# A fused attention and expert kernel on one core: products in runs of three, three and two pairs over two steps, and four scatters at four places

### Which function is being tuned?

```
x = x + 0.5 * ffn(layernorm(x))
x = x + attn(layernorm(x))          # 16 heads of width 8, 4 k/v heads, rotary positions, softmax
x = x + 0.5 * ffn(layernorm(x))

def ffn(x):
    x = x + msa(layernorm(x) * ln1_w + ln1_b)     # 16 heads of width 8, softmax(q k / sqrt(8)) v, w_proj
    y = layernorm(x) * ln2_w + ln2_b
    return x + the MLP (128 -> 512 -> 128, gelu) of the one expert of 8 whose gate is largest, per token
```

### What was edited?

On TensorE, two steps are now written as one function, `two_steps`. The eight pairs come in runs of three, three and two. Between them stand products of three, three and two quarters of 128 queries each, and they lie up to one and a half steps behind their scores. The group of the even step moves behind the second run and its products. `Plan` writes the order of the banks to match: four maxima and two more, the group, the last two. ScalarE does copy_out and its group after the sixth exponential of two steps (TURNS = 5) for the fourth. VectorE does three takes, its group, norms and choices, then the fourth take. On POOL, a batch's four scatters, which stood together at k = 1, are now issued one at k = 1, one at k = 2 and two at k = 3 (the first of these ahead of the norm, the other at the end of the group's work). The stages and the amount of work are as before.

```
         for n in range(self.last):                                  # Plan
-            for kt in range(QT):
-                if n + AHEAD < self.last:
-                    self.put([("max", n + AHEAD, kt, j) for j in range(J)])
+            for kt in range(0, QT, 2):
+                ahead = n + AHEAD < self.last
+                self.put([("max", n + AHEAD, kt, j) for j in range(J) if ahead])
+                self.put([("max", n + AHEAD, kt + 1, j) for j in range(2) if ahead])
                 self.group(n, kt)
+                self.put([("max", n + AHEAD, kt + 1, j) for j in range(2, J) if ahead])
...
-            def scatter(f):
+            def scatter(f, tile):
...
                     if k == 3:
+                        f = (n - 13) // G
+                        if 0 <= f < nb - 3 and plan.ffn(f):
+                            scatter(f, 2)
...
                     if plan.attended(n) is not None:
                         add(plan.attended(n))
+                    f = (n - 13) // G
+                    if k and 0 <= f < nb - 3 and plan.ffn(f):
+                        scatter(f, (0, 0, 1, 3)[k])
...
-            def weigh(n, kt, half):
-                if half == 0:
-                    pe.wait_ge(s.probs, (n * QT + kt + 1) * J)
+            def weigh(step, first, count):
+
+                n, kt = step // QT, step % QT
+                if first == 0:
+                    pe.wait_ge(s.probs, (step + 1) * J)
...
+            def pair(n, kt, i):
                 m = n + AHEAD
-                if kt == 0:
+                if kt == 0 and i == 0:
                     pe.wait_ge(s.max_rows[n % SLOTS], 32 * (n // SLOTS + 1))
                     if m < last:
                         loaded(m)
-                for half in range(2):
-                    for i, j in enumerate((2 * half + 1, 2 * half)):
-                        if half == 1:
-                            score(n, kt, j)
-                        if m < last:
-                            max_score(m, kt, 2 * half + i)
-                        if half == 0:
-                            score(n, kt, j)
-                    if kt:
-                        weigh(n, kt - 1, half)
-                    elif n:
-                        weigh(n - 1, QT - 1, half)
+                if i >= 2:
+                    score(n, kt, i ^ 1)
+                if m < last:
+                    max_score(m, kt, i)
+                if i < 2:
+                    score(n, kt, i ^ 1)
+
+            def two_steps(n, kt):
+
+                step = QT * n + kt
+                for i in range(3):
+                    pair(n, kt, i)
+                if step:
+                    weigh(step - 2, 2, 2)
+                    weigh(step - 1, 0, 1)
+                pair(n, kt, 3)
+                for i in range(2):
+                    pair(n, kt + 1, i)
+                if step:
+                    weigh(step - 1, 1, 3)
                 group(n, kt)
+                for i in range(2, J):
+                    pair(n, kt + 1, i)
+                weigh(step, 0, 2)
...
-                        if kt == 0 and n:                             # ScalarE
-                            copy_out(n - 1)
-                        group(n, kt)
+                            if x % (2 * J) == TURNS:
+                                if kt == 1 and n:
+                                    copy_out(n - 1)
+                                group(n, kt - 1)
...
-                    for kt in range(QT):                              # VectorE
-                        if n + AHEAD < last:
-                            take_max(n + AHEAD, kt, 0)
-                            take_max(n + AHEAD, kt, 1)
-                            if kt == QT - 1:
-                                split_max(n + AHEAD)
+                    for kt in range(0, QT, 2):
+                        ahead = n + AHEAD < last
+                        for k, half in ((kt, 0), (kt, 1), (kt + 1, 0)) if ahead else ():
+                            take_max(n + AHEAD, k, half)
                         group(n, kt)
                         norms(n, kt)
                         choices(n, kt)
+                        if ahead:
+                            take_max(n + AHEAD, kt + 1, 1)
+                            if kt + 2 == QT:
+                                split_max(n + AHEAD)
+                        norms(n, kt + 1)
+                        choices(n, kt + 1)
```

More of the change, by code:

```diff
@@ L51 @@
 EXPS = 3
-HALF = S // 2
+TURNS = 5
 AHEAD = 2
@@ L685, in norm_again @@
                 pool.wait_ge(s.renormed, i + 1)
-            def scatter(f):
+            def scatter(f, tile):
                 i = f - first_ffn
+                t = QT * i + tile
                 pool.wait_ge(s.located, i + 1)
[L690 to L693, removed]
+                nc.gpsimd.indirect_dma_start(
+                    c.sorted_x[:, :], bass.IndirectOffsetOnAxis(ap=c.pos[:, t:t + 1], axis=0),
+                    c.rows[:, t, :], None).then_inc(s.scattered[half_of(f)], 16)
             def scatter_slowly(f):
[L696 to L701, removed]
+                for tile in range(QT):
+                    scatter(f, tile)
                     yield
@@ L769, in main @@
                             locate(nc.gpsimd, link, f, c.temp[0])
-                            scatter(f)
                     if k == 2:
@@ L847, in weigh @@
                         released(pe, "v", n // G)
-                q = slice(half * HALF, (half + 1) * HALF)
+                q = slice(first * P, (first + count) * P)
                 for j in range(J):
                     ins = nc.tensor.matmul(outp[32 * j:32 * j + V1, q], v4[:, n // G % VSLOTS, kt, n % G, j, :], prob[:, kt, j, q],
-                                           start=(kt == 0 and half == 0), stop=(kt == QT - 1 and half == 1))
-                if half == 1:
+                                           start=(kt == 0 and first == 0), stop=(kt == QT - 1 and first + count == QT))
+                if first + count == QT:
                     ins.then_inc(s.pv, 1)
@@ L968, in maxima @@
                     max_score(n, qt, j)
-            def step(n, kt):
+            def pair(n, kt, i):
                 m = n + AHEAD
-                if kt == 0:
+                if kt == 0 and i == 0:
                     pe.wait_ge(s.max_rows[n % SLOTS], 32 * (n // SLOTS + 1))
@@ L1014, in main @@
                 for n in range(last):
-                    for kt in range(QT):
-                        step(n, kt)
-                for half in range(2):
-                    weigh(last - 1, QT - 1, half)
+                    for kt in range(0, QT, 2):
+                        two_steps(n, kt)
+                weigh(QT * last - 2, 2, 2)
+                weigh(QT * last - 1, 0, QT)
             def tail():
```

### What did one profiled run look like?

One profiled execution on the slowest core, in us unless ns is written; L12 is line 12 of the kernel. 1 busy time (PEld: TensorE's weight loads), 2 busy tenths in 40 slices (PEclk: granted clock), 3 DMA queues, 4 the chain that ended last, 5 costly groups with the idle time before them and its releaser, 6 DMA issues.

```text
span 1565.0 us, 35538 instructions
## 1 busy us (share of the span) xinstructions
PE 1407.5 (90%) x12228; PEld 688.6 (44%) x12228; DVE 1185.2 (76%) x1945; ACT 1125.0 (72%) x2148; POOL 638.5 (41%) x972
## 2 busy tenths in 40 slices
PE   2899999999999885999999999999999999999895
PEld 1333334333339873333333333333333343335895
DVE  5788888888855254888888888888888888884532
ACT  1378887788785452788888888788787878777553
POOL 2422344551226555334544453233325544213753
PEclk8699999999999987899999999999999999999998
DMA  4344333433102315333322333332333233111233
GB/s 120 93 112 114 103 99 107 135 97 90 47 26 59 106 49 154 84 89 93 94 80 67 95 95 102 87 89 68 93 94 82 71 101 100 56 40 37 72 114 103
DMA packets 101424, 137.60 MB, mean 88 GB/s; under 512 B 29665, under 2 KB 72033, under 8 KB 101249
## 3 DMA queue, kind: packets, MB, share of 16 engines
q1 hardware_dynamic: 70864, 85.82, 18.4%
q0 software_dynamic: 24000, 45.04, 11.9%
q10 hardware_dynamic: 6384, 4.47, 1.0%
HBM read 79.05 MB, written 53.51 MB: 85 GB/s over the span
## 4 chain that ended last, share of the span: by engine, by line
PE 55%; DVE 30%; issue 6%; SPq 2%; POOL 2%; DMA 2%; ACT 1%; DVEq 0%; ACTq 0%; POOLq 0%
DVE maxima L1209 26%; PE banks L850 14%; PE banks L838 11%; PE banks L822 11%; PE banks L1553 4%; PE banks L877 3%; PE banks L1562 3%; PE banks L859 3%; PE banks L903 1%; PE banks L884 1%; SPq L463 1%; POOL by_token L1536 1%; DVE stats L1286 1%; DVE split L1217 1%; POOL sorted_x L699 1%
## 5 line engine op out<-in xcount | busy, mean ns | idle before, releaser
L1209 DVE TENSOR_REDUCE maxima<-banks 128x2 f32<-128x1024 f32 x768 | 924.3, 1222 | 172.5 <-PE banks L822 167.5
L1180 ACT ACTIVATE work<-banks 128x512 f32<-128x512 f32 x1536 | 829.7, 597 | 148.4 <-PE banks L838 134.8
L822 PE MATMUL banks<-K,Q 64*128 64x512 f32 x1536 | 571.8, 462 | 56.6 <-DVE maxima L1209 36.3
L838 PE MATMUL banks<-Q,K 64*128 64x512 f32 x1536 | 567.2, 451 | 0.6
L850 PE MATMUL banks<-work,V 128*9 128x256 f32 x6144 | 477.0, 382 | 1.6 <-ACT work L1180 0.8
L822 PEld LDWEIGHTS banks<-K,Q 64*128 64x128 f32 x1536 | 229.6, 190 | 214.8 <-DVE maxima L1209 125.1
L838 PEld LDWEIGHTS banks<-Q,K 64*128 64x128 f32 x1536 | 229.2, 186 | 181.6 <-issue 158.5
L850 PEld LDWEIGHTS banks<-work,V 128*9 128x9 f32 x6144 | 91.5, 88 | 275.9 <-issue 204.2
L714 POOL TENSOR_TENSOR lo<-full,hi 128x512 fp32r<-128x512 f32 x42 | 53.7, 1279 | 228.7 <-ACT hi L1058 121.5
L1616 DVE COPY work<-w 128x512 f32 x88 | 44.1, 502 | 86.9 <-PE banks L1553 76.0
L1562 PE MATMUL banks<-w,work 128*128 x736 | 102.8, 285 | 3.5 <-issue 1.9
(11 more groups left out here) (188 smaller groups left out, 1354.8 us busy)
## 6 DMA issues: line engine op xcount, KB each, us to landing
Q<-q_scratch SPq DMA_DIRECT2D x188, 128.0 KB, 2.6
K<-k_scratch SPq DMA_DIRECT2D x376, 64.0 KB, 2.4
Q<-zero_rows SPq DMA_DIRECT2D x182, 64.0 KB, 2.2
q_scratch<-hi POOLq DMA_DIRECT2D x42, 256.0 KB, 4.6
q_scratch<-lo POOLq DMA_DIRECT2D x42, 256.0 KB, 6.9
k_scratch<-hi POOLq DMA_DIRECT2D x21, 256.0 KB, 4.4
k_scratch<-lo POOLq DMA_DIRECT2D x21, 256.0 KB, 6.5
work<-sorted_x SPq DMA_DIRECT2D x76, 66.0 KB, 1.9
```

The costliest lines, as they stand in the source:

```text
L822: fill(nc.tensor.matmul(bank, q4[parts(j), n % SLOTS, j // 2, qt * P:(qt + 1) * P], k4[parts(j), n % SLOTS, j // 2, :], start=True, stop=T ...
L838: nc.tensor.matmul(scp[x % EXPS][:, :], k4[parts(j), n % SLOTS, j // 2, kt * P:(kt + 1) * P], q4[parts(j), n % SLOTS, j // 2, :], start=Tr ...
L1180: nc.scalar.activation(prob[:, kt, j ^ 1, :], scp[x % EXPS][:, :], ACT.Exp, scale=SCALE).then_inc(s.probs, 1)
L1209: nc.vector.tensor_reduce(c.maxima[:, at:at + 9:8], c.banks[:, k * S:(k + 2) * S].rearrange("p (m n) -> p m n", m=2), AX.X, ALU.max).then_ ...
```

### How fast was the old version?

| what | us |
|---|---|
| median of three runs | 1563.97 |
| lowest and highest | 1563.52 to 1566.28 |
| the profiled execution | 1566.73 |
| its span in the profile | 1565.0 |

### Faster or slower?

Slower: a run takes 3.4% more time than it did.

The changed kernel takes 1614.64 us (median of 8 runs, 1612.27 to 1618.27) against 1563.57 us for the kernel before beside it (8 runs, 1556.60 to 1566.28). The ratio is **1.0336, 95% interval 1.0316 to 1.0356**: 51 us slower, where 55 were forecast (1619, from 1570 to 1650). The profiled executions have spans of 1565.0 and 1612.2 us.

The account below looks back on a forecast made before the run. No engine saturated: a loop through TensorE and VectorE's maxima bounds the kernel. 9.5 batches at +2.7 us and 13.5 at +2.2 gave +55 us: 1622 against the profiled execution, 1619 at the median; range 1570 to 1650.

Parts of the forecast that it names:

- The two waits: TensorE, per two steps: third maximum waits for the seventh's bank, +0.47 us; group waits for the fourth's, 0.31 more.
- The terms of the middle attention: Per two steps: +0.45 us four times, +0.34 twice, +0.30, -0.11; sum +2.7 us on a batch of 50.40.
- The term for four transposes: Two steps at kt = 0 with four transposes: 6.06 us before, 6.36 after, +0.30.
- The expert batches: Expert attention: gentler places at q and k, the rest much as in middle batches; +2.2 us on 51.94.
- ScalarE's lag of 0.25 us: Expert batches, steps with ScalarE's two copies of q or k: about 0.25 us added, half of one more copy.
- The sum: 23 batches with maxima ahead: 9.5 x 2.7 + 13.5 x 2.2 = +55 us; steps without maxima at nothing.
- The third pair: TensorE, inside a run: a further pair costs 0.23 us, an estimate, upper end 0.34.
- three quarters of products: TensorE, products between runs: 0.55 + 0.21 = 0.76 us, lower end 0.66, upper end 0.98.
- The signs to look for: TensorE waits of 0.4 to 0.5 us before the third maximum; middle batch 53.1 us, TensorE busy about 87%.
- The rival of a gain: Banks return within 1.22 us, nothing waits, runs save 184 x 0.32 = 59 us: 1505 us; chance 0.12.
- the first ring: Four banks between TensorE's maxima and VectorE's takes: 1.80 us must pass from a run's last maximum to bank reuse.
- The scatters: POOL's forty scatter DMAs, 1.0 us each: moved behind other work, zero cost; without idle cover 10 us.

Follow-up runs that it names:

- half takes: Each VectorE take reads 256 of 512 columns per bank, leaving work out: kernel before 1486.03 us (0.952), changed kernel 1468.30 us (0.9409).
- single takes: Each VectorE take of two banks split into two takes of one bank: changed kernel 1524.94 us (0.9753), kernel before 1524.40 us (0.9753).

### Why was the prediction right, and where it was off?

- *The two waits.* m2 waits for the bank of m6 in every double step that was looked at, and the group for that of m3 in those where it was forecast (out or a projection), with 1.28 and 1.28 to 1.34 from take to load where 1.27 and 1.33 were taken. With takes that hold the banks for less time the sign of the whole change turned. This step is shown, not only argued.
- *The terms of the middle attention.* +2.7 us a batch forecast, +2.4 to +2.7 measured in its batches. The term for four transposes was too small by 0.13 in the batch shown: by 0.04 also where the split ahead of it runs freely (6.40 us for 6.36), the rest where GpSimd holds it (799.51, 0.70 us for 0.17), which the trace before hardly shows.
- *The expert batches.* Forecast +2.2 us each, measured +1.8 where all its terms are at work. The step that failed is ScalarE's lag of 0.25 us, taken twice, at q and at k: q went from 7.02 to 6.95 us and k from 6.64 to 6.52. Without the lag the forecast was 6.96 and 6.50. 13.5 batches x 0.5 = 7 us, which is more than the whole miss of 4. So the total is closer than its terms, and that is luck: two double steps at kt = 0 of an expert batch grew by 0.35 and 0.42 us where 0.30 had been put for each. Why ScalarE's second copy did not hold anything up isn't shown.
- *The sum.* The double steps of both streams add 52 us in the two traces; the profiled spans differ by 47, since the stretch between the streams was 5 shorter in the second. Runs of the kernel before lie 10 us apart, so nothing is made of those 5.
- *The third pair* costs 0.23 us, and three quarters of products 0.77 (0.76 taken). Both lie where they were put. That ScalarE would make the third score late at kt = 0 (0.52 to 0.53 behind the start of the run) was not in the prediction; it cost nothing as long as m2 came later still. The rule of the Trainium skill (TensorE: Matmul & The Clock Gate, The mechanism) by which a weight load overlaps only matmuls of another row group would have made the third pair 0.34; the measurement decides for 0.23.
- *The signs to look for.* TensorE's busy share was to fall to 87%; it stayed at 96%, because a score alone streams while its partner waits. That sign was wrong, the rest (the wait, 53.1 us for the batch) was right.
- *The rival of a gain* needed banks back within 1.22 us. With half takes m2's load comes 0.87 behind the take, and the load beside it waits for ScalarE, not for this bank; the gain is there, but 11 to 18 us instead of 59: behind the first ring stands a second, ScalarE's three banks of scores, which a run of three empties in one go. How the missing 40 us split between it and GpSimd's holds stays open. With single takes the holds cost some 13 us more in the new order than in the old (an estimate, above).
- *The scatters* cost nothing, as forecast, and the run with the scatters alone shows it: 0.1% longer, interval from 0.03% shorter to 0.23% longer.

### What carries over to other kernels?

Before work is regrouped into longer runs, write down the order of the users of each ring of buffers and, for every reuse, the time that passes between last write and reuse against the time that the reader needs (here 0.53 + 1.27 us); longer runs save switches between pairs and products (about 0.1 us each, an estimate from the rows ahead of the prediction) but bring the closest reuse nearer, and the shortest distance counts, not the mean. A reader that takes two buffers at once halves the ring: single takes cost 8% more reading and gave 2.5% of the kernel in the old order. And when one wait has been removed, work out the next one by the same constants before expecting its whole length back.

### What did the hardware show that was not expected?

- VectorE's operations on 16 columns of SBUF that met one of GpSimd's on 512 columns ended with it: 0.94 us for 0.17, with a common end at 787.65 and 787.63 us. Cutting two of GpSimd's operations in four left the sum of these holds at 18.8 us for 18.6 with single takes, as four parts take 1.8 us for 1.28.
- A matmul of a pair whose partner waits streams alone and keeps TensorE's busy share at 96% while each double step grows by 0.4 us.
- A third pair on the same halves of the array follows the second after 0.23 us, its loads running beside the matmuls of the same halves.
